# A graph layer and attention on one core: the adjacency matrix loaded and prepared in blocks of four row tiles with four accumulating strips, and two reorderings in attention

**Profiler page.** One profiled execution on the slowest core, in us unless ns is written; L12 is line 12 of the kernel. 1 busy time (PEld: TensorE's weight loads), 2 busy tenths in 40 slices (PEclk: granted clock), 3 DMA queues, 4 the chain that ended last, 5 costly groups with the idle time before them and its releaser, 6 DMA issues.

```text
span 897.1 us, 11660 instructions
## 1 busy us (share of the span) xinstructions
PE 855.6 (95%) x3894; PEld 715.9 (80%) x3894; DVE 539.1 (60%) x1065; ACT 261.3 (29%) x639; POOL 17.4 (2%) x28
## 2 busy tenths in 40 slices
PE   2879999999999999999999979999999999999998
PEld 1778888888888888888899958887887788787886
DVE  6786333335567777777545476556662866546674
ACT  0685233234232222222212122312222222312242
POOL 0110000000000000000000000000000000000000
PEclk9999999999999999999999989999999999999999
DMA  9940001200096777775200356515555355515571
GB/s 355 420 175 1 1 0 56 84 0 0 14 150 135 140 141 136 141 138 107 94 1 1 80 102 123 119 48 117 118 118 118 57 120 121 122 49 118 118 117 47
DMA packets 160114, 91.94 MB, mean 102 GB/s; under 512 B 135888, under 2 KB 135888, under 8 KB 155984
## 3 DMA queue, kind: packets, MB, share of 16 engines
q1 hardware_dynamic: 160080, 91.51, 43.9%
HBM read 66.33 MB, written 8.39 MB: 83 GB/s over the span
## 4 chain that ended last, share of the span: by engine, by line
PE 65%; DVE 12%; DMA 11%; issue 6%; ACT 4%; SPq 2%; DVEq 0%; ACTq 0%
PE bank L228 21%; PE bank L229 21%; PE bank L230 21%; DMA P_blk<-prob 8%; DVE P_T L786 4%; ACT prob L700 3%; DMA S<-in_adj 3%; DVE prob L1062 2%; SPq L238 2%; DVE ring_lo L791 2%; DVE junk L1067 1%; PE bank L431 1%; DVE S L835 1%; PE bank L359 0%; PE bank L348 0%
## 5 line engine op out<-in xcount | busy, mean ns | idle before, releaser
L228 PE MATMUL bank<-V,ring_hi 128*128 128x512 f32 x256 | 101.3, 396 | 7.3 <-DVE ring_lo L791 7.2
L228 PE MATMUL bank<-G_hi,ring_hi 128*128 128x512 f32 x256 | 100.4, 392 | 4.8 <-DVE G_lo L871 4.8
L228 PE MATMUL bank<-U,ring_hi 128*128 128x512 f32 x256 | 101.3, 396 | 0.2 <-DVE ring_lo L775 0.2
L229 PE MATMUL bank<-V,ring_hi 128*128 128x512 f32 x256 | 100.4, 392 | 0.0
L229 PE MATMUL bank<-G_lo,ring_hi 128*128 128x512 f32 x256 | 100.3, 392 | 0.0
L230 PE MATMUL bank<-V,ring_lo 128*128 128x512 f32 x256 | 100.1, 391 | 0.0
L230 PE MATMUL bank<-G_hi,ring_lo 128*128 128x512 f32 x256 | 100.1, 391 | 0.0
L230 PE MATMUL bank<-U,ring_lo 128*128 128x512 f32 x256 | 99.9, 390 | 0.0
L229 PE MATMUL bank<-U,ring_hi 128*128 128x512 f32 x256 | 99.7, 389 | 0.0
L230 PE MATMUL bank<-HT,q_T 128*128 128x512 f32 x256 | 99.6, 389 | 0.0
L228 PE MATMUL bank<-HT,q_T 128*128 128x512 f32 x256 | 99.6, 389 | 0.0
(11 more groups left out here) (128 smaller groups left out, 1428.1 us busy)
## 6 DMA issues: line engine op xcount, KB each, us to landing
S<-in_adj SPq DMA_DIRECT2D x16, 1024.0 KB, 20.4
A_blk<-in_adj SPq DMA_DIRECT2D x64, 256.0 KB, 4.8
prob<-in_adj SPq DMA_DIRECT2D x16, 1024.0 KB, 4.8
P_blk<-prob SPq DMA_DIRECT2D x60, 256.0 KB, 6.9
H<-in_x SPq DMA_DIRECT2D x4, 1024.0 KB, 13.8
x_in<-in_x SPq DMA_DIRECT2D x16, 256.0 KB, 2.6
x_scratch<-x_out SPq DMA_DIRECT2D x16, 256.0 KB, 2.0
x_in<-x_scratch SPq DMA_DIRECT2D x16, 256.0 KB, 2.7
```

The lines of the kernel that those rows point to most:

```text
L228: nc.tensor.matmul(pe_out, hi_l, hi_r, start=first, stop=False)
L229: nc.tensor.matmul(pe_out, hi_l, lo_r, start=False, stop=False)
```

**Starting point.**

| | before |
|---|---|
| median of 3 runs | 899.49 us (898.97 to 899.65) |
| time of the profiled execution | 898.93 us |
| its span in the profile | 897.1 us |
| TensorE matmul busy | 855.6 us (95%), 3894 instructions |
| VectorE busy | 539.1 us (60%) |
| ScalarE busy | 261.3 us (29%) |
| GpSimd busy | 17.4 us (2%) |

**Computes.**

```python
# x: 2048 x 512, adj: 2048 x 2048, W_*: 512 x 512, all float32
def gnn(x, A):
    a = (A + A.T) * 0.5 + eye(2048)
    dinv = where(a.sum(1) > 0, a.sum(1) ** -0.5, 0.0)
    return A @ (dinv[:, None] * a * dinv[None, :]) @ x
h = relu(layernorm(x));  x = x + gnn(h, adj)
h = relu(layernorm(x))
q, k, v = h @ W_q.T + b_q, h @ W_k.T + b_k, h @ W_v.T + b_v
z = (q @ k.T) / sqrt(512) * adj
z = where(z == 0, -10000, z)
x = x + relu(softmax(z, axis=1) @ v)
```

**Modification.** A is fetched in 4x4 blocks of 512x512 elements, a block and its mirror together. Batches of one row tile and up to four column tiles are transposed, added and mirrored with two PSUM banks for each direction. Degrees, scales and the tiles of G are made group by group of four row tiles. While later blocks are prepared, the first four strips of stage 1 accumulate in four banks, one row tile of S at a time. The centring of x moves from VectorE to GpSimd, and ScalarE writes all mirror blocks, up to 128x512 in one instruction. In attention VectorE scores the second half of tile 1 and takes its maximum ahead of the transposes of tile 0; for each later group of four tiles, ScalarE makes q's first two tiles ahead of the exponentials, where it made one, and VectorE completes the first one ahead of a score.

```diff
 MASKED = -10000.0
 SCALE = 1.0 / float(D) ** 0.5
 TINY = 1.17549435e-38
+FIRST = QT
+LAG_M, LAG_X = 6, 20
...
     ring_hi = [at(f"ring_hi{b}", [P, QT, P], f32r, REG_R + 2 * KB * b) for b in range(2)]
     ring_lo = [at(f"ring_lo{b}", [P, QT, P], f32r, REG_R + 4 * KB + 2 * KB * b) for b in range(2)]
-    PARTS = NQ + NT
-    row_parts = at("row_parts", [P, NT, PARTS], f32, REG_G + 30 * KB)
-    bn0 = at("bn0", [P, NT, 6], f32, REG_G + 29 * KB)
-    mv0 = at("mv0", [P, NT, 2], f32, REG_G + 28 * KB)
-    ident2 = at("ident2", [P, P], f32, REG_G + 27 * KB)
+    PARTS = NQ + 1
+    ident2 = at("ident2", [P, P], f32, REG_R + 8 * KB + 512)
+    bn0 = at("bn0", [P, NT, 6], f32, REG_R + 9 * KB)
+    mv0 = at("mv0", [P, NT, 2], f32, REG_R + 9 * KB + 512)
+    row_parts = at("row_parts", [P, NT, PARTS], f32, REG_R + 10 * KB)
     ident = at("ident", [P, P], f32, REG_R + 8 * KB)
     wrow = at("wrow", [P, D], f32, REG_R + 8 * KB + 512)
     bv_row = at("bv_row", [P, D], f32, REG_R + 10 * KB + 512)
...
         out_stored = [sem(f"out_stored{i}") for i in range(2)]
         ident_step, ident_ready, half_ready = sem("ident_step"), sem("ident_ready"), sem("half_ready")
-        t0_done, s_added, parts_act, mirror_done = (sem(k) for k in ("t0_done", "s_added", "parts_act", "mirror_done"))
-        parts_zero, parts_dve, ident2_ready = sem("parts_zero"), sem("parts_dve"), sem("ident2_ready")
+        t0_done, s_added, mirror_done, mirrored = (sem(k) for k in ("t0_done", "s_added", "mirror_done", "mirrored"))
+        ident2_ready, parts_zero = sem("ident2_ready"), sem("parts_zero")
         bn0_ready, mv0_ready, var0_ready, rstd0_ready = (
             sem(k) for k in ("bn0_ready", "mv0_ready", "var0_ready", "rstd0_ready"))
         h0_ready, deg_ready, deg_min_ready, deg_pos_ready, dpow_ready, pos_rstd_ready, g_scale_ready, hdinv_ready = (
...
+        PAIRS = [(g, h) for g in range(NQ) for h in range(g, NQ)]
+        BATCHES = QT * len(PAIRS)
+        def batch(n):
+            (g, h), i = PAIRS[n // QT], n % QT
+            return QT * g + i, QT * h + i if g == h else QT * h, QT * h + QT
+        def mirror_of(n):
+            (g, h), i = PAIRS[n // QT], n % QT
+            return QT * h + i, QT * g, QT * g + i if g == h else QT * g + QT
         def mirrors(n):
-            return sum(below(r, c1_) - c0_ for k, (r, b, c0_, c1_) in enumerate(STEPS0[:n + 1]) if by_dve(k) == by_dve(n))
-        def mirror_steps(n):
-            return sum(below(r, c1_) > c0_ for r, b, c0_, c1_ in STEPS0[:n + 1])
-        DVE_SHARE = 13
-        STAGE_AT = (7, 10, 13)
-        AHEAD = 3
+            return n - sum(1 for q, (g, h) in enumerate(PAIRS) if g == h and QT * q < n)
+        def own(g):
+            return PAIRS.index((g, g))
+        def rows_added(g):
+            return QT * (PAIRS.index((g, NQ - 1)) + 1)
+        def rows_mirrored(g):
+            return mirrors(QT * own(g) + QT)
+        MIRRORS = mirrors(BATCHES)
...
         def _(sp):
-            for r in range(NT):
-                sp.dma_start(S[:, r, :], adj[r * P:(r + 1) * P, :]).then_inc(a_in[r], 16)
-                if r < 4:
-                    sp.dma_start(H0[:, 4 * r:4 * r + 4, :], x_t[:, 4 * r:4 * r + 4, :]).then_inc(x_in0[r], 16)
+            def block_in(q, g, h):
+                sp.dma_start(S[:, QT * g:QT * g + QT, h * D:(h + 1) * D],
+                             adj[g * D:(g + 1) * D, h * D:(h + 1) * D].rearrange("(t p) c -> p t c", p=P)).then_inc(a_in[q], 16)
+            for q, (g, h) in enumerate(PAIRS):
+                block_in(q, g, h)
+                if g != h:
+                    block_in(q, h, g)
+                if h == min(g + 1, NQ - 1):
+                    sp.dma_start(H0[:, QT * g:QT * g + QT, :], x_t[:, QT * g:QT * g + QT, :]).then_inc(x_in0[g], 16)
...
+            sp.wait_ge(lo_ready, NT // 2 * NQ)
             sp.dma_start(bv_row[:, :], b_v.partition_broadcast(P)).then_inc(bias_in, 16)
-            sp.wait_ge(lo_ready, NT // 2 * NQ)
             for n, w_dram in enumerate((wq_t, wk_t, wv_t)):
                 for h in range(2):
...
             def blocks(t, j):
                 place = P_blk_last if isinstance(t, int) and t == NT - 1 else P_blk
+                if isinstance(t, int) and t == 1:
+                    sp.wait_ge(pt_ready, NQ)
...
+            def forward(n):
+                t, c0_, c1_ = batch(n)
+                g, h = PAIRS[n // QT]
+                if n % QT == 0:
+                    pe.wait_ge(a_in[n // QT], 16 if g == h else 32)
+                if n >= 2:
+                    pe.wait_ge(s_added, n - 1)
+                for c in range(c0_, c1_):
+                    blk = FWD[n % 2][:, (c - c0_) * P:(c - c0_ + 1) * P]
+                    if c > t:
+                        last = nc.tensor.transpose(blk, S[:, c, t * P:(t + 1) * P], ident[:, :])
+                    else:
+                        if n == 0:
+                            pe.wait_ge(ident2_ready, 1)
+                        nc.tensor.matmul(blk, S[:, t, t * P:(t + 1) * P], ident[:, :], start=True, stop=False)
+                        last = nc.tensor.matmul(blk, ident2[:, :], ident[:, :], start=False, stop=True)
+                last.then_inc(t0_done, 1)
             def mirror(n):
-                r, b, c0_, c1_ = STEPS0[n]
-                if below(r, c1_) == c0_:
+                c, t0_, t1_ = mirror_of(n)
+                if t0_ == t1_:
                     return
-                pe.wait_ge(s_added, n + 1)
-                if n >= 4 and mirrors(n - 4):
-                    pe.wait_ge(parts_dve if by_dve(n - 4) else parts_act, mirrors(n - 4))
-                for c in range(c0_, below(r, c1_)):
-                    last = nc.tensor.transpose(bank[2 * (n % 4)][:, (c - c0_) * P:(c - c0_ + 1) * P],
-                                               S[:, r, c * P:(c + 1) * P], ident[:, :])
+                g, h = PAIRS[n // QT]
+                pe.wait_ge(s_added, n if g == h else n - n % QT + QT)
+                if mirrors(n) >= 2:
+                    pe.wait_ge(mirrored, mirrors(n) - 1)
+                for t in range(t0_, t1_):
+                    last = nc.tensor.transpose(MIR[mirrors(n) % 2][:, (t - t0_) * P:(t - t0_ + 1) * P],
+                                               S[:, t, c * P:(c + 1) * P], ident[:, :])
                 last.then_inc(mirror_done, 1)
...
+            def first_tile(t, k):
+                if k == 0:
+                    pe.wait_ge(lo_ready, t + 1)
+                    pe.wait_ge(g_ready, t + 1)
+                last = three(ACC[k][:, :], ring_hi[t % 2][:, k, :], ring_lo[t % 2][:, k, :],
+                             G_hi[:, t, :], G_lo[:, t, :], t == 0, t == NT - 1)
+                if k == FIRST - 1:
+                    last.then_inc(ring_used, 1)
+            for n in range(LAG_X + FIRST * NT):
+                if LAG_M <= n < BATCHES + LAG_M:
+                    mirror(n - LAG_M)
+                if n >= LAG_X:
+                    first_tile((n - LAG_X) // FIRST, (n - LAG_X) % FIRST)
+                if n < BATCHES:
+                    forward(n)
             def phase1(m, j):
-                pe.wait_ge(u_ready, m - 1)
+                if isinstance(m, int) and m < FIRST + 2:
+                    pe.wait_ge(mirrored, MIRRORS)
+                else:
+                    pe.wait_ge(u_ready, m - 1)
                 for q in range(NQ):
                     pe.wait_ge(lo_ready, NQ * m + q + 1)
...
-            for n in range(2 * NQ):
-                q, m = n // 2, n % 2
-                pe.wait_ge(lo_ready, n + 1)
-                for k in range(QT):
-                    t = QT * q + k
-                    pe.wait_ge(g_ready, t + 1)
-                    last = three(Y[m][:, :], ring_hi[m][:, k, :], ring_lo[m][:, k, :],
-                                 G_hi[:, t, :], G_lo[:, t, :], t == 0, t == NT - 1)
-                last.then_inc(ring_used, 1)
-            with pe.Fori(1, NT // 2) as i:
+            for m in range(FIRST, FIRST + 2):
+                phase1(m, m % 2)
+            with pe.Fori(FIRST // 2 + 1, NT // 2) as i:
                 for j in range(2):
                     phase1(2 * i + j, j)
...
+            pe.wait_ge(u_ready, FIRST)
             m_product(0)
             pe.wait_ge(bsum_lo_ready, 2)
+            pe.wait_ge(s_added, BATCHES)
             pe.wait_ge(ones_ready, 2)
...
-            act.wait_ge(parts_zero, 1)
-            for n, (r, b, c0_, c1_) in enumerate(STEPS0):
-                if not by_dve(n) and below(r, c1_) > c0_:
-                    act.wait_ge(mirror_done, mirror_steps(n))
-                    for c in range(c0_, below(r, c1_)):
-                        nc.scalar.activation(S[:, c, r * P:(r + 1) * P],
-                                             bank[2 * (n % 4)][:, (c - c0_) * P:(c - c0_ + 1) * P], ACT.Copy,
-                                             accum_out=row_parts[:, c, NQ + r:NQ + r + 1]).then_inc(parts_act, 1)
-            act.wait_ge(parts_dve, mirrors(len(STEPS0) - 1))
```

(280 more changed lines are left out.)

16 lines of the change are left out of this document (3 added, 13 removed).

**Forecast.** The prediction expected VectorE to set when the last block is added, near 66 us, with TensorE full afterwards. It summed 899.5 - 12.5 (start) - 2.5 (attention) = 884.5 us, and predicted 884 us, between 873 and 893 us.

**After the run.** New time over old: 0.9769, so faster.

The changed kernel takes 878.64 us (877.30 to 879.16, 4 runs) where the kernel before took 899.23 us in the same comparison: a ratio of 0.9769, with an interval of 0.9752 to 0.9786. It is 20.6 us faster; 884 us was forecast, between 873 and 893 us. The profiled execution, at 877.3 us, is the fastest of the four; its span is 875.5 us against 897.1 us. TensorE is idle for 875.5 - 849.7 = 25.8 us of it instead of 897.1 - 855.6 = 41.5 us, and its busy time is 5.9 us shorter for the same 3894 matmuls. About half of the 5.9 us is pace: in the profile before, eight products at the start of stage 1 and eight behind the long wait in attention start 0.43 us apart, where 0.23 us is the full pace (16 x 0.2 = 3.2 us); in the profile after, the products in these two places keep the full pace, and it is transposes before 24 us that run at the lower clock.

The account below looks back on a forecast made before the run.

Parts of the forecast that it names:

- 12.5 us for the start: Stage 1's first four strips end at about 98.5 us instead of about 111 us, 12.5 us sooner.
- 2.5 us for attention: In attention, TensorE's 4.5 us of waits for q_T can fall by half; 2.5 us counted there.
- The start, that products fill the gaps between the transposes: Up to 66.75 us TensorE only transposes; the change puts products of the first four strips, 192 matmuls, 42.9 us, between the transposes.
- Its size: After the last addition near 66 us, 29.5 us of matmuls and 2.6 us of transposes remain; strips end at about 98.5 us.
- That VectorE sets the pace of the preparation: Before the last block is added: VectorE's additions 31 us, statistics 14, low parts 10, small ones 2; end near 66 us.
- That centring on GpSimd is beside the path: In the start, centring leaves VectorE for GpSimd and is beside the path there; no time was counted for it.
- Attention, that the 5.8 us wait belongs to a DMA which the change leaves alone: In attention, of TensorE's 7.2 us waiting for ring_lo, 5.8 us is the first tile's, for a DMA left in place.
- The q tiles, that TensorE's 4.5 us of waits for them fall by half: In attention, TensorE's 4.5 us of waits for q_T can fall by half.
- The way in which it could end slower: 2 KB-row blocks, GpSimd's centring and in-order waits add over 0.6 us per 24 late batches: 15 us, 902 us; slower 0.04.

**Why the prediction held in its sum and was wrong in its split.**

The kernel became 20.6 us faster (ratio 0.9769, interval 0.9752 to 0.9786), from 899.2 to 878.6 us; the forecast was 884 us, within 873 to 893 us. The cause of the outcome is two gains of nearly the same size, each shown alone: with only the new start the kernel took 890.4 us (ratio 0.9905), with only the new order in attention 887.7 us (ratio 0.9877). The forecast had 12.5 us for the start and 2.5 us for attention; measured alone, they are 9.0 and 10.9 us. The sum stayed inside its range with one half too large by 3.5 us and the other too small by 8.4 us; that the two errors went opposite ways is luck.

- **The start, that products fill the gaps between the transposes: right.** With the products held back until the transposes are over, and the copies that feed them with them, the kernel took 896.6 us, 17.9 us more than the changed one. Up to stage 2 TensorE was then idle for 27.9 us instead of 17.8, and busy for 236.8 us instead of 228.3 for the same matmuls. Of the pace the forecast counted only the 1.7 us that stage 1's first eight products lose in the kernel before; the rest of its gain is gaps that are filled. The granted clock between 40 and 60 us was 1.00 with the products between the transposes (TensorE busy for 19.1 us) and 0.76 without (busy for 14.2 us); in the kernel before, with transposes alone but busy for 19.2 us, it was 1.00. The Trainium skill, "TensorE: Matmul & The Clock Gate", section "Loop structure matters more than you think", says that back-to-back matmuls keep TensorE warm, and that a long DMA wait between them makes it run cold, at the lower clock. The trace agrees in direction, with waits of at most 3.0 us between 40 and 80 us, most of them for VectorE.
- **Its size: a little too large.** The step was that the first four strips of stage 1 end about 98.5 us, with nothing in the way once the last block is added near 66 us. The last addition started at 66.99 us. But the strips ended at 101.5 us (112.0 us in the kernel before), and stage 2 began 10.5 us sooner in the changed kernel's profile, not 12.5, and 8.5 us sooner in that of the start alone (248.1 against 256.6 us). What was missing in the sum, beside that 1 us, is the wait of 2.3 us that ended at 79.6 us: VectorE waited in its order for the fourth group's scales, which stood behind four centrings on GpSimd at about 2.1 us each. In the profile with the start alone, matmuls at half pace followed that wait (granted clock 0.91 between 80 and 100 us, 81 instructions in place of 90); in the changed kernel's profile none did (1.00). That profile is of the fastest execution, so 10.5 us is the better end of what the start gave; 9.0 us is the difference of the medians.
- **That VectorE sets the pace of the preparation: wrong as a reason.** The chain of waits shows TensorE alone from 42.45 to 63.7 us, and between 40 and 60 us TensorE was busy for 19.09 and VectorE for 16.92 us. The forecast priced all 40 additions at 0.69 + 0.08 us, 31 us; up to 67.9 us they took 24.1 us, since 12 of the 40 are narrower than 128x512 and the accumulator read overlaps the addition before it. From 24 to 67.9 us VectorE was busy for 36.7 us and TensorE for 41.0. That the last block was added where it was forecast, within 1 us, is therefore in part luck. With 7.8 us of centring on VectorE as well, the kernel took 879.7 us, no different within the intervals.
- **That centring on GpSimd is beside the path: wrong by its trace, with no effect on the time that the intervals show.** Four of its 2.1 us pieces stand in the chain at 67.17 us. Yet moving all sixteen to VectorE gave nothing (879.7 against 878.6 us): the wait of 2.3 us fell to 1.0 us, and waits for additions rose from 1.1 to 5.2 us.
- **Attention, that the 5.8 us wait belongs to a DMA which the change leaves alone: wrong, and the step that made the sum too small.** The forecast counted the wait as staying. It was not the wait ahead of the first tile's products but the one in the middle of them: the high part of the third quarter, on ScalarE, stood behind the exponentials of the second tile, and these waited 7.21 us for a maximum that VectorE took only after the first tile's transposes. With the second tile's scores and maximum put back behind the transposes the kernel took 885.4 us, 6.8 us more than the changed one: the 5.8 us wait and the matmuls at half pace behind it are back, less the wait of 1.7 us that the changed kernel has in its place. The list of waits gives the engine that came last, VectorE's ring_lo; its place in time (528.5 to 534.3 us, after two quarters) would have told which ring_lo it was.
- **The q tiles, that TensorE's 4.5 us of waits for them fall by half: too small.** The waits vanished; with q's order put back as well the kernel took another 5.0 us (890.4 against 885.4 us).
- **The way in which it could end slower: did not happen.** Between 20 and 40 us the transfers, now in blocks of 2 KB rows, ran at 386 GB/s where they had run at 417, and TensorE still waited less for A (12.8 against 20.7 us). But a cost of that kind is there: with the products taken out from between the transposes, stage 2 began 8.1 us later than in the kernel before. With the products in their place it does not show in the time.

**What to carry to other kernels.**

- Place a long wait in time, between the instruction before and the one after it, before giving it a cause; and when engine A waits for B, look at what B's own queue had in front, two engines back if need be. Here a maximum on VectorE held up exponentials on ScalarE, which held up an unrelated copy, which held up TensorE.
- Independent products put between short transposes can pay twice. Here TensorE's idle time fell by 10.1 us and its busy time for the same matmuls by 8.5 us, with a granted clock of 0.99 instead of 0.95 up to stage 2. The form of the preparation alone (blocks, wider copies, grouped degrees) lost time here without them.
- In a fixed order, work that waits on a slow helper should stand behind work that is ready. The chain of the changed kernel suggests this; no run here tries it.

**What the runs showed of the hardware.**

- The same centring, 128x512 float32 with one tensor input, took 482 ns on VectorE and 2107 ns on GpSimd, 4.4 times as long. The Trainium skill, "GPSIMD Engine Reference", section "4.1 Engine selection", puts GpSimd at about half VectorE's speed for operations with two inputs and at roughly line rate for one. This is a one-input operation, and it was far from that here; the measurement decides. The group in the profile after (count, busy us, mean ns, idle before):

```profile
L1251 POOL TENSOR_SCALAR H<-H,mv 128x512 f32<-128x512 f32 x16 | 33.5, 2107 | 32.0 <-DVE mv L854 31.7
```

- Back to back, a mirror copy with row sums of 128x512 starts on ScalarE every 0.57 us (47.83 and 48.40 us in the profile after), and one of 128x128 every 0.25 us (45.96, 46.21, 46.46 and 46.71 us in the profile before), so four of these take 1.0 us. The listed durations are longer (591 ns and 196 ns for the accumulator read of the wide one), because an instruction and the next one overlap; adding them up would overstate the cost.
- After a wait of the same length (2.3 us) at the same place, the changed kernel's profile has full pace at once, and the two profiles in which all or part of attention's change was put back have eight or so matmuls at some 0.43 us each instead of 0.23 us. The same start kept or lost about 1.6 us, with no difference in the code up to there.
